# A gated delta-rule block on one core: taps of one position handed from VectorE to TensorE, sums of squares through narrow products, and a new order

## The chip, the core and the metric

The kernel runs on one core of one Trainium2 chip. The metric is device time in microseconds of one execution, lower is better; the profiled execution also gives a span, from the core's first to its last instruction. Five engines run side by side, each through its own instructions in program order, and wait on semaphores for each other: TensorE (PE, its weight loads are listed as PEld), VectorE (DVE), ScalarE (ACT), GpSimd (POOL) and SyncE (SP), which issues the DMAs here.

## The reference

A layer on x of 2048 tokens by 128, 8 heads, keys of 128, values of 32 per head, then a three-layer network of +1/-1 weights, each with a residual and a layer norm. Cut to what is computed:

```python
beta  = sigmoid(x @ Wb) * 2
alpha = exp(-exp(A_log) * softplus(x @ Wa + dt_bias))
q = l2norm(silu(causal_conv4(x @ Wq)))      # 8 heads x 128, four taps per channel
k = l2norm(silu(causal_conv4(x @ Wk)))
v = silu(causal_conv4(x @ Wv))              # 8 heads x 32
for each token t, each head:                # state: 32 x 128
    retained = state @ k_t
    state = alpha_t * (state - beta_t * outer(retained, k_t)) + beta_t * outer(v_t, k_t)
    o_t = state @ q_t
out = rmsnorm(o) * o_norm_w * silu(x @ Wg) @ Wo
x = layernorm(x + out)
h = [x, -x]; for (k, s) in layers: h = s * (h @ sign(k)), relu(h) * 2 between layers
x = layernorm(x + h)
```

## The kernel before

**Tiles and units.** Tokens go in batches of 256 (`BT`, 8 batches, numbered 0 to 7) for the projections and the norms, in tiles of 128 for the decay, the scores, the output and the network, and in chunks of 64 (`C`, 32 chunks, four per batch) for the recurrence. Per chunk the token loop is solved in blocks: the recurrence reads the state (`read`, `readq`), forms a right-hand side (`rhs`), multiplies it by the inverse of a triangular matrix per head (`solve`), and updates the state (`state`). PE multiplies `sol` by `keyd` into `recur_ps` (L1873), and DVE adds the decayed old state (L1574), 32 times, strictly one after another.

**Projections.** There are nine positions per batch: eight hold a head's keys and queries, the ninth the values. A position has two slots, each a `begin` or `proj` step of PE. For most positions the four taps of the convolution are folded into the weights: 4 taps x 3 half-precision parts = 12 products of 128x256 per slot (L1741 on `w_taps`), and ACT applies the silu. Positions in `APART` take only the newest tap on PE (3 products on `w_plain`); ACT copies the raw result out (L1203), scales it by the newest tap (L1206), and DVE adds the three older taps with six multiply-adds of 128x256 (L1466), after which ACT does the silu (L1216). Before, `APART` holds positions 6 and 7.

**Norms.** POOL squares every position (`sq`, L1091), and per pair of positions PE sums the squares over 128 channels (`norm2`, L1769): 16 products with `sq` as the stationary operand (64 columns of it) and a column of ones moving, so one result column each, in `bank7`. DVE takes a batch's 32 columns out (`logs`, L1445), ACT takes the logarithm, DVE forms `cneg`, POOL builds the decay argument, and from there come the decays (L1795), the scores (L1805) and the matrix that must be inverted.

**The inverse.** The triangular matrix goes by DMA through `scratch` in DRAM to a layout with one unit per partition (`xinv`, `unit`), DVE inverts it by 30 dependent pairs of instructions per batch (`prod` L1520 and `xinv` L1523, with L1511 clearing and setting the diagonal at both ends), and the blocks go back by DMA to `umat`.

**Order.** Nothing is scheduled by hand: `order` gives every step a nominal time, and `arrange` then plays a list scheduler. It knows how long each step occupies each engine (`WORK`), what it needs (`before`), what is urgent, and writes one fixed order for each engine. `fill_gaps` puts extra products without use (`fill`, L1941, 128x512) where the plan sees TensorE idle after the last projection, so that its clock is kept up. The semaphores are derived from these orders, so that a wrong duration costs waiting and nothing else. `WAITING` is the number of tiles whose layer-norm result (`xn`) can wait for the network.

## Time and profile before

| | before |
|---|---|
| median of 3 runs | 560.21 us (557.14 to 563.08) |
| the profiled execution | 564.01 us, its span 562.3 us |
| PE busy | 516.7 us (92%), 8092 instructions |
| DVE busy | 444.0 us (79%) |
| ACT busy | 276.5 us (49%) |
| POOL busy | 156.1 us (28%) |
| mean granted TensorE clock | 0.968 |

The profile names groups of instructions by line, engine and out<-in. A TensorE product of single-precision operands is listed as two entries, so x32 there is 16 products; half-precision products are one entry each, and so are transposes. Busy time of PE includes the modelled end of each product, so that a row's length is longer than the distance to the next row when products overlap. In the timeline this distance, from start to start, is what a group costs.

### The profile page before, as it was taken

The page shows a single profiled execution, that of the slowest core. Times are in us where ns is not written, and L with a number is a line of the kernel's source. Part 1 is how long each engine was busy: PE and PEld are TensorE (multiplying, and loading weights), DVE is VectorE, ACT ScalarE, POOL GpSimd, SP SyncE. Part 2 cuts the span into 40 slices and gives each one's busy share as a digit, 9 for nine tenths or more (in the row PEclk, how much of TensorE's full clock was granted, in tenths as well). Part 3 has the DMA queues.
Part 4 walks back from the last instruction along what each step waited for, and adds up shares of the span by engine and source line. Part 5 has one row for each costly group of instructions (what it writes and reads, how often), then busy time and mean ns, then how long its engine had stood idle before and what let it go on. Part 6 is the DMA issues. An engine that isn't in the chain of part 4 may idle for free.

```text
span 562.3 us, 19585 instructions
## 1 busy us (share of the span) xinstructions
PE 516.7 (92%) x8092; PEld 428.2 (76%) x8092; DVE 444.0 (79%) x1249; ACT 276.5 (49%) x557; POOL 156.1 (28%) x170
## 2 busy tenths in 40 slices
PE   2989889977999899999998899998999997999996
PEld 2877778865788788878887688787887793698774
DVE  3798387997698986699968995899698778687774
ACT  4434387346425447566655665486452241237332
POOL 2067854524323102321241323223321201001000
PEclk9999999999899899999998999899996999799999
DMA  7630003004204103300420042003200240110000
GB/s 220 179 87 3 2 1 76 3 15 76 35 3 77 35 2 68 64 7 3 82 48 3 11 76 47 2 11 70 52 3 7 46 82 5 27 29 9 17 10 16
DMA packets 83018, 22.61 MB, mean 40 GB/s; under 512 B 72561, under 2 KB 79985, under 8 KB 82929
## 3 DMA queue, kind: packets, MB, share of 16 engines
q1 hardware_dynamic: 82928, 21.36, 18.1%
q8 instruction: 64, 1.05, 0.8%
q14 instruction: 26, 0.20, 0.1%
HBM read 16.09 MB, written 5.24 MB: 38 GB/s over the span
## 4 chain that ended last, share of the span: by engine, by line
PE 54%; DVE 24%; issue 9%; POOL 4%; DMA 4%; SPq 3%; ACT 1%; DVEq 0%; POOLq 0%; ACTq 0%
PE bank L1741 14%; DVE prod L1520 7%; DVE xinv L1523 5%; PE bank L1925 4%; PE recur_ps L1873 4%; PE bank L1805 4%; PE bank L1941 4%; PE bank L1769 3%; PE recur_ps L1850 3%; PE recur_ps L1861 2%; PE recur_ps L1842 2%; PE recur_ps L1883 2%; DVE kq L1466 2%; POOL sq L1091 2%; DMA unit<-scratch 2%
## 5 line engine op out<-in xcount | busy, mean ns | idle before, releaser
L1741 PE MATMUL bank<-x,w_taps 128*128 128x256 f16 x1344 | 165.5, 279 | 2.9 <-ACT kq L1206 1.5
L1741 PEld LDWEIGHTS bank<-x,w_taps 128*128 128x128 f16 x1344 | 128.4, 99 | 25.9 <-ACT kq L1206 2.3
L1091 POOL TENSOR_TENSOR sq<-kq 128x512 f32<-128x512 f32 x64 | 71.8, 1134 | 130.1 <-PE bank L1769 56.0
L1523 DVE TENSOR_TENSOR xinv<-xinv,prod 128x30 f32<-128x30 f32 (+7 forms) x240 | 73.0, 304 | 8.2
L1520 DVE TENSOR_TENSOR prod<-xinv,unit 128x30 f32<-128x30 f32 (+7 forms) x240 | 72.4, 302 | 5.5
L1122 POOL TENSOR_TENSOR state_g<-state,decay_end 128x256 f32<-128x256 f32 x32 | 20.6, 645 | 172.0 <-DVE state L1574 172.0
L1466 DVE SCALAR_TENSOR_TENSOR kq<-raw,tap_of,kq 128x256 f32<-128x256 f32 x96 | 51.0, 588 | 0.1
L1210 ACT ACTIVATE kq<-bank 128x512 f32<-128x512 f32 x48 | 28.3, 594 | 45.0 <-PE bank L1741 44.8
L1330 ACT ACT_TABLE_LOAD x36 | 46.2, 1283 | 0.6
L1769 PEld LDWEIGHTS bank<-ones,sq 128*64 128x64 f32 x1024 | 33.3, 141 | 10.2 <-issue 6.2
L1769 PE MATMUL bank<-ones,sq 128*64 128x1 f32 x1024 | 35.9, 200 | 3.8 <-POOL sq L1091 3.6
L1873 PEld LDWEIGHTS recur_ps<-sol,keyd 64*128 64x128 f32 x512 | 31.6, 189 | 9.9 <-issue 9.1
L1873 PE MATMUL recur_ps<-sol,keyd 64*128 64x32 f32 x512 | 34.9, 276 | 2.3 <-issue 2.1
L1805 PE MATMUL bank<-kq 128*64 128x128 f32 x512 | 32.5, 277 | 2.1 <-DVE keyd L1545 2.1
L1941 PE MATMUL bank<-w 128*128 128x512 f16 x118 | 32.5, 420 | 0.0
L1925 PE MATMUL bank<-h,w 128*128 128x128 f16 x512 | 31.2, 219 | 0.9 <-DVE h L1650 0.8
L1805 PEld LDWEIGHTS bank<-kq 128*64 128x64 f32 x512 | 27.7, 137 | 5.2 <-issue 2.3
L1269 ACT ACTIVATE sol<-recur_ps 128x128 f32<-128x128 f32 x32 | 8.9, 277 | 45.0 <-PE recur_ps L1861 44.8
L1925 PEld LDWEIGHTS bank<-h,w 128*128 128x128 f16 x512 | 29.0, 98 | 2.4 <-issue 1.1
L1842 PE MATMUL recur_ps<-state,kq 128*64 128x32 f32 x512 | 21.8, 229 | 6.9 <-DVE state L1574 6.9
L1842 PEld LDWEIGHTS recur_ps<-state,kq 128*64 128x64 f32 x512 | 18.4, 143 | 12.7 <-DVE state L1574 9.2
L1650 DVE SCALAR_TENSOR_TENSOR h<-bank,h 128x512 f16<-128x512 f32 x32 | 21.9, 684 | 7.4 <-ACT h L1314 3.9
(155 smaller groups left out, 899.8 us busy)
## 6 DMA issues: line engine op xcount, KB each, us to landing
unit<-scratch SPq DMA_DIRECT2D x32, 128.0 KB, 2.8
scratch<-nmat SPq DMA_DIRECT2D x64, 32.0 KB, 1.7
xinv<-scratch SPq DMA_DIRECT2D x32, 64.0 KB, 2.6
scratch<-xinv SPq DMA_DIRECT2D x32, 64.0 KB, 2.2
umat<-scratch SPq DMA_DIRECT2D x64, 32.0 KB, 2.0
kq<-in_L_attn_conv_k SPq DMA_DIRECT2D x6, 256.0 KB, 6.9
kq<-in_L_attn_conv_q SPq DMA_DIRECT2D x6, 256.0 KB, 7.6
nmat<-in_L_attn_x SPq DMA_DIRECT2D x4, 256.0 KB, 4.3
```

Source lines behind the costliest of these rows:

```text
L1091: nc.gpsimd.tensor_tensor(sq[:, pos % 2, :].rearrange("p (n t) -> p n t", t=2 * C), src, src, ALU.mult).then_inc(sq_done, 1)
L1330: nc.scalar.preload_act_table_set(LN_EXP)
L1466: vec.scalar_tensor_tensor(out=kept, in0=raw[:, k, slot, j:j + BT].rearrange("p (n t) -> p n t", t=C), scalar=tap_of[:, 2 * k + slot, j:j ...
L1520: vec.tensor_tensor(cut, over(xinv[:, 0:rows, i], n), unit[:, i, i + 1:B].unsqueeze(1).to_broadcast([P, rows, n]), ALU.mult).then_inc(inv_ ...
L1523: vec.tensor_tensor(xinv[:, 0:rows, i + 1:B], xinv[:, 0:rows, i + 1:B], cut, ALU.add).then_inc(inv_step, 1)
L1741: last = mm(dst, w if pos in APART else w[:, j * P:(j + 1) * P], x16[:, x_part, b * BT + j:(b + 1) * BT + j], start=(j == js[0] and n == 0 ...
L1769: last = mm(norm_of(b)[side(hh), col:col + 1], sq[:, hh, (2 * n + w) * C:(2 * n + w + 1) * C], ones[:, :], start=True, stop=True)
L1805: last = mm(ps[side(hh), h * 2 * C:(h + 1) * 2 * C], chunk_k(s, HH * hh + h, i), both, start=True, stop=True)
L1842: last = mm(read_ps[side(hh), h * VD:(h + 1) * VD], chunk_k(s, HH * hh + h, i), state[:, c % 2, (HH * hh + h) * VD:(HH * hh + h + 1) * VD] ...
L1873: last = mm(state_ps[:, hh, h * VD:(h + 1) * VD], keyd[side(hh), c // 2 % 2, HH * a + h, :], sol[side(hh), h * VD:(h + 1) * VD], start=Tru ...
L1925: last = mm(ps[:, cols], w1[:, k, cols], h1[:, part, k * P:(k + 1) * P], start=(k == 0 and part == 0), stop=(k == 3 and part == 1))
L1941: mm(proj_bank[n % 2][:, :], w0[:, 0:P], w1[:, n % 4, :], start=True, stop=True)
```

## The change

It does four things.

1. `APART` becomes `(6,)`. Position 7 gets its four taps folded into the weights like most others. The two weight slots of position 7 are built at full width at the start, and two more tap vectors of 256 KB come in by DMA.
2. `norm2` has its operands exchanged. The squares now move (256 columns), and a selector of 32 columns with a one in a single column (`pick`) is stationary; four such products, one for each half and side, write four 32-partition groups of `bank7` and add up over the batch's pairs. At the batch's end a new step `rows` copies the sums out on ACT (`nrow`, 128x256) and turns them back with eight small products with the identity on PE. `logs` then reads the same 32 columns as before. There is one such area instead of two, so that the first pair of a batch waits until DVE has taken the batch before (`n2_max`).
3. The durations of `WORK`, the start times and the weight of `norm2` in the planner are other numbers, and pairs and squares are handed on in order of batches. All engines' orders change with them.
4. `WAITING` goes from 8 to 5. `read` of chunk 0 waits for `lnb_done`.

The core of the diff:

```diff
-WAITING = 8
+WAITING = 5
-APART = (6, 7)
+APART = (6,)
...
+        put(at(NSTEP) + 2.55, "rows", b, 0)
...
-    "norm2": (("pe", 1.1),),
-    "logs": (("pe", 0.0), ("dve", 0.2), ("act", 0.7)),
+    "norm2": (("pe", 0.55),),
+    "rows": (("act", 0.45), ("pe", 0.55)),
+    "logs": (("dve", 0.2), ("act", 0.7)),
...
-    "decay": (("pool", 2.3), ("pe", 0.95), ("dve", 0.7), ("act", 0.9)),
+    "decay": (("pool", 2.4), ("pe", 1.1), ("dve", 0.7), ("act", 0.9)),
...
+            def rows(b):
+                act.wait_ge(n2_done, max(pair_use[b, h] for h in range(HH)) + 1)
+                if b >= 1:
+                    act.wait_ge(rows_sel, b)
+                nc.scalar.activation(nrow[:, :], norm_rows, ACT.Copy).then_inc(rows_out, 1)
...
             def norm2(b, h):
-                if logs_before[b, h] > 0:
-                    pe.wait_ge(n2_max, logs_before[b, h])
+                if b >= 1:
+                    pe.wait_ge(n2_max, b)
                 pe.wait_ge(sq_done, 2 * pair_use[b, h] + 2)
+                for hh in range(2):
+                    for w in range(2):
+                        n = 2 * hh + (1 - w if hh == 0 else w)
+                        last = mm(norm_rows[B * n:B * (n + 1), :], pick[:, HH - 1 - h:HH - 1 - h + B],
+                                  sq[:, hh, :].rearrange("p (n w t) -> p n w t", w=2, t=C)[:, :, w, :],
+                                  start=(h == pairs_of[b][0]), stop=(h == pairs_of[b][-1]))
+                last.then_inc(n2_done, 1)
+
+            def rows(b):
+                pe.wait_ge(rows_out, b + 1)
                 for n in range(CPB):
-                    for w in range(2):
-                        for hh in range(2):
-                            col = (1 - w if hh == 0 else w) * TPB * H + n * HH + h
-                            last = mm(norm_of(b)[side(hh), col:col + 1],
-                                      sq[:, hh, (2 * n + w) * C:(2 * n + w + 1) * C], ones[:, :], start=True, stop=True)
-                last.then_inc(n2_done, 1)
+                    for hh in range(2):
+                        last = mm(norm_cols[side(hh), :].rearrange("p (w n h) -> p w n h", w=2, h=HH)[:, :, n, :],
+                                  nrow[:, n * C:(n + 1) * C],
+                                  ident[:, :].rearrange("p (g r) -> p g r", r=B)[:, 2 * hh:2 * hh + 2, 0:HH], start=True, stop=True)
+                last.then_inc(rows_sel, 1)
```

Counted over the whole program, PE has 1536 products on `w_taps` (1344 before), 48 on `w_plain` (96), 128 narrow products on `pick` instead of 512 on `ones`, 64 new ones on `nrow`, and 121 fills (118). DVE has 48 multiply-adds of L1466's kind (96). ACT has 77 table loads (71).

What the new order does is seen at three places. The first is TensorE where the sums of squares end, batch 7's last `norm2`. Before:

```order
L1788 MATMUL bank<-ident,vT 128x128 x4
L1825 MATMUL bank<-umat,z 32x32 x16
L1769 MATMUL bank<-ones,sq 64x1 x16
L1861 MATMUL recur_ps<-rhs,umat 64x32 x8
L1941 MATMUL bank<-w 128x512 x13
L1892 MATMUL bank<-ident,o_t 128x128 x2
L1941 MATMUL bank<-w 128x512 x7
L1873 MATMUL recur_ps<-sol,keyd 128x32 x8
L1795 MATMUL bank<-g_tri,same_chunk 128x512
```

And in the changed kernel (its L1787 is the new `norm2`, L1796 is `rows`, L1903 is what L1873 was, L1971 the fill):

```order
L1760 MATMUL bank<-x,w_taps 128x256 x12
L1787 MATMUL bank<-sq,pick 32x256 x4
L1903 MATMUL recur_ps<-sol,keyd 128x32 x8
L1936 MATMUL bank<-ident,xn 128x128
L1760 MATMUL bank<-x,w_taps 128x256 x12
L1796 MATMUL bank<-ident,nrow 64x2x4 x8
L1872 MATMUL recur_ps<-state,kq 64x32 x8
L1945 MATMUL bank<-xh,w 128x128 x8
L1860 MATMUL bank<-ident,kq 128x128 x4
L1922 MATMUL bank<-ident,o_t 128x128 x2
```

Before, 21 state products stand ahead of the last sums and 20 fills follow soon; now 23 stand ahead of `rows`, projections still stand between, and three fills follow later.

The second is VectorE within the last inverse (batch 7). Before, chunk 24's state update and other work stand between its pairs:

```order
L1574 TENSOR_TENSOR state<-recur_ps,state_g 128x256
L1520 TENSOR_TENSOR prod<-xinv,unit 128x120
L1523 TENSOR_TENSOR xinv<-xinv,prod 128x10x12
L1520 TENSOR_TENSOR prod<-xinv,unit 128x110
L1523 TENSOR_TENSOR xinv<-xinv,prod 128x10x11
L1520 TENSOR_TENSOR prod<-xinv,unit 128x110
L1523 TENSOR_TENSOR xinv<-xinv,prod 128x11x10
L1520 TENSOR_TENSOR prod<-xinv,unit 128x99
L1523 TENSOR_TENSOR xinv<-xinv,prod 128x11x9
L1553 TENSOR_TENSOR gpk<-recur_ps,decay_kq 128x128
L1559 TENSOR_TENSOR rhs<-nv,gpk 128x128
```

In the changed kernel chunk 25's update and its successor's right-hand side stand ahead of it, and its 60 instructions and the clears at both ends stand together (the first are shown):

```order
L1593 TENSOR_TENSOR state<-recur_ps,state_g 128x256
L1644 TENSOR_TENSOR x<-bank,xres 128x128
L1634 BN_STATS stats<-x 128x6
L1636 BN_AGGR mv<-stats 128x2
L1572 TENSOR_TENSOR gpk<-recur_ps,decay_kq 128x128
L1578 TENSOR_TENSOR rhs<-nv,gpk 128x128
L1530 MEMSET xinv 64x16 x2
L1539 TENSOR_TENSOR prod<-xinv,unit 128x30
L1542 TENSOR_TENSOR xinv<-xinv,prod 128x30
```

What moved is the recurrence out of the inverse, most of it to a place ahead of it.

The third is TensorE while that inverse runs. Before, 32 fills in a row, then the products on chunk 24's state:

```order
L1941 MATMUL bank<-w 128x512 x32
L1842 MATMUL recur_ps<-state,kq 64x32 x8
L1883 MATMUL recur_ps<-sol,amat 64x32 x8
L1850 MATMUL recur_ps<-state,kq 64x32 x8
L1941 MATMUL bank<-w 128x512 x4
```

In the changed kernel there are 79, after chunk 25, and chunk 26's state product comes behind them:

```order
L1891 MATMUL recur_ps<-rhs,umat 64x32 x8
L1880 MATMUL recur_ps<-state,kq 64x32 x8
L1971 MATMUL bank<-w 128x512 x79
L1955 MATMUL bank<-h,w 128x128 x32
L1903 MATMUL recur_ps<-sol,keyd 128x32 x8
```

The fills of several places have become one row of them, one step of the recurrence later.

## Rows read from the trace of the kernel before

**Rows 1.** The page, sections 1 and 2: busy us; granted clock in 40 slices, tenths.
```profile
PE 516.7 (92%) x8092; PEld 428.2 (76%) x8092; DVE 444.0 (79%) x1249; ACT 276.5 (49%) x557; POOL 156.1 (28%) x170
PEclk9999999999899899999998999899996999799999
```
**Rows 2.** Windows by stage: start:end, length, busy per engine (instructions), clock, DMA share, GB/s.
```profile
0.00:95.00 95.00, 78.17 (x947) 66.23 (x948) 67.53 (x113) 50.51 (x94) 48.65 (x58) 1.00 0.31 81
95.00:155.00 60.00, 52.41 (x719) 42.19 (x719) 46.98 (x125) 30.91 (x51) 24.00 (x23) 0.97 0.20 36
155.00:430.00 275.00, 263.11 (x4526) 225.13 (x4524) 233.60 (x716) 150.71 (x290) 71.36 (x75) 0.97 0.18 34
430.00:465.00 35.00, 35.00 (x596) 27.43 (x596) 26.59 (x83) 11.59 (x35) 5.09 (x6) 0.94 0.28 53
465.00:490.00 25.00, 21.29 (x153) 11.54 (x152) 19.76 (x73) 3.04 (x6) 2.16 (x3) 0.80 0.07 12
490.00:562.00 72.00, 66.72 (x1170) 55.70 (x1166) 49.56 (x142) 29.71 (x83) 4.83 (x7) 0.99 0.07 17
```
**Rows 3.** Chain of work that ended last, in order of time: start us, us, what.
```profile
84.70 1.90 PE bank L1805 x32
87.95 0.91 PE bank L1769 x32
...
193.46 2.74 PE bank L1741 x24
...
304.24 1.03 PE bank L1769 x32
...
323.59 1.05 PE bank L1795 x2
```
**Rows 4.** Groups by line with shapes: busy us, mean ns, idle before.
```profile
L1466 DVE SCALAR_TENSOR_TENSOR kq<-raw,tap_of,kq 128x256 f32<-128x256 f32 x96 | 51.0, 588 | 0.1
...
L1403 DVE SCALAR_TENSOR_TENSOR dec<-umat,kq 128x512 f32<-128x512 f32 x12 | 14.0, 1182 | 1.9 <-DMA kq<-in_L_attn_conv_q 1.2 <-DMA kq<-in_L_attn_conv_k 0.5
...
L1412 DVE TENSOR_TENSOR w_taps<-dec,w_taps 128x512 f16<-128x512 f32 x14 | 12.8, 915 | 0.0
```
**Rows 5.** Who waited for whom, PE, 95 to 430 us: us in total, times, longest.
```profile
PE recur_ps L1842 <- DVE state L1574: 3.5, 5, 1.7
PE bank L1805 <- DVE keyd L1545: 2.1, 1, 2.1
PE bank L1795 <- POOL g_tri L1106: 2.0, 1, 2.0
PE bank L1832 <- ACT gate L1222: 1.8, 1, 1.8
```
**Rows 6.** Timeline of PE: start us, length us, what, number of entries.
```profile
417.12 1.10 PE L1769 MATMUL bank<-ones,sq 128*64 128x1 f32 x32
...
428.13 1.87 PE L1769 MATMUL bank<-ones,sq 128*64 128x1 f32 x32
429.94 1.06 PE L1861 MATMUL recur_ps<-rhs,umat 64*64 64x32 f32 x16
```
**Rows 7.** Timeline of PE at one step of the recurrence late in the program.
```profile
488.09 1.08 PE L1873 MATMUL recur_ps<-sol,keyd 64*128 64x32 f32 x16
489.10 0.71 PE L1900 MATMUL bank<-wo,oT 128*128 128x128 f32 x4
489.74 0.66 PE L1842 MATMUL recur_ps<-state,kq 128*64 128x32 f32 x16
490.33 0.62 PE L1915 MATMUL bank<-xh,w 128*128 128x128 f16 x8
```
**Rows 8.** Windows at two stretches with the clock at its lower level.
```profile
424.00:430.00 6.00, 6.00 (x108) 5.42 (x107) 4.78 (x15) 1.51 (x5) 0.96 (x1) 0.50 0.05 14
...
476.00:482.00 6.00, 5.46 (x64) 3.88 (x66) 5.55 (x21) 0.00 (x0) 0.61 (x1) 0.50 0.00 1
```
**Rows 9.** Timeline of DVE: sums taken, last scores, last inverse's start and end, chunk 25.
```profile
430.05 0.19 DVE L1445 TENSOR_SCALAR lnn<-bank 128x32 f32<-128x32 f32 x1 [0.96 <-PE bank L1769]
...
450.35 0.41 DVE L1501 TENSOR_TENSOR amat<-bank,dec 128x256 f32<-128x256 f32 x1
...
464.50 0.22 DVE L1511 MEMSET xinv<- 64x16 f32 x2 [2.03 <-DMA unit<-scratch]
...
485.87 0.22 DVE L1511 MEMSET xinv<- 64x16 f32 x2
...
489.22 0.42 DVE L1574 TENSOR_TENSOR state<-recur_ps,state_g 128x256 f32<-128x256 f32 x1 [3.13 <-PE recur_ps L1873]
```

More of the change, by code:

```diff
@@ L62 @@
 LEAD = 84.0
-URGENT = {"solve": 6.0, "state": 6.0, "read": 6.0, "gpq": 6.0, "decay": 40.0, "scores": 40.0, "logs": 40.0, "cneg": 40.0,
+URGENT = {"solve": 6.0, "state": 6.0, "read": 6.0, "gpq": 6.0, "decay": 40.0, "scores": 40.0, "rows": 40.0, "logs": 40.0, "cneg": 40.0,
           "norm2": 20.0, "units": 40.0, "turn": 10.0, "cross1": 10.0, "cross2": 10.0, "blocks": 30.0, "block": 30.0,
@@ L292 @@
 FIRST = 11.0
-GATES_READY = 17.0
-WEIGHTS = 48.0
+GATES_READY = 20.7
+WEIGHTS = 56.0
 HOP = 0.15
-WARMTH = {"begin": 1.44, "proj": 1.44, "scores": 1.0, "state": -0.2, "cross1": -0.4, "cross2": -0.4, "norm2": -0.75, "keys": 0.3,
+WARMTH = {"begin": 1.44, "proj": 1.44, "scores": 1.0, "state": -0.2, "cross1": -0.4, "cross2": -0.4, "norm2": 0.1, "keys": 0.3,
           "vals": 0.3, "gate": 0.72, "mid": 1.79, "up": 0.45, "down": 0.45, "mix": 0.5, "turn_o": 0.15, "decay": 0.2}
@@ L328, in before @@
     at = (name, engine)
-    if name in ("begin", "proj", "curve", "norm2", "logs") and step in earlier:
+    if name in ("begin", "proj", "curve", "norm2", "rows", "logs") and step in earlier:
         for eng, other in earlier[step].get(engine, ()):
@@ L360, in before @@
     elif at == ("scores", "pe"):
-        need("pe", "logs", chunk // CPB, 0)
+        need("pe", "rows", chunk // CPB, 0)
     elif at == ("scores", "dve"):
@@ L395, in before @@
     elif at == ("keys", "pe"):
-        need("pe", "logs", chunk // CPB, 0)
+        need("pe", "rows", chunk // CPB, 0)
     elif at == ("keys", "dve"):
@@ L423, in before @@
         of_chunk("dve", "state", chunk - 1)
-        need("pe", "logs", chunk // CPB, 0)
+        need("pe", "rows", chunk // CPB, 0)
     elif at == ("read", "dve"):
@@ L487, in arrange @@
     nominal = {st[1:]: st[0] for st in steps}
[L488 removed]
+    earlier, last_proj, last_pair, pools, projs, pairs, rows, logs = {}, None, None, [], [], [], [], []
     for st in sorted(steps):
@@ L552, in length @@
         if step[0] in ("begin", "proj") and step[2] in APART:
-            work += {"pe": -1.05, "act": 1.15 if step[1] > 0 else 0.85, "pool": -1.1}[engine]
+            work += {"pe": -1.0, "act": 1.15 if step[1] > 0 else 0.85, "pool": -1.1}[engine]
         if step[0] == "invert":
@@ L619, in fill_gaps @@
     pe = orders["pe"]
-    last = max(n for n, (_, step) in enumerate(pe) if step[0] in ("begin", "proj", "norm2"))
+    last = max(n for n, (_, step) in enumerate(pe) if step[0] in ("begin", "proj", "norm2", "rows"))
     out, n = pe[:last + 1], 0
@@ L1331, in _ @@
                 loaded = table
-                if name == "logs":
+                if name == "rows":
+                    rows(s)
+                elif name == "logs":
                     logs(s)
@@ L1839, in read @@
                     pe.wait_ge(state_done, c)
+                else:
+                    pe.wait_ge(lnb_done, 1)
                 for h in range(HH):
@@ L1949, in _ @@
                     cum()
+                elif name == "rows":
+                    rows(s)
                 elif name == "gate":
```

64 lines of the change are left out of this document (36 added, 28 removed).

## The prediction

> **What bounds the kernel now.** I read busy time first: TensorE 516.7 of 562.3 us, VectorE 444.0, the others far less [rows 1]. Then the stages [rows 2]. From 155 to 430 us PE is busy 263.11 of 275 us and DVE 233.60, so the projections' stage is bound by PE, with DVE close behind and stopping it now and then. PE names DVE in waits of 3.5 us (the state), 2.1 us (`keyd`) and smaller ones, and POOL and ACT in waits of 2.0 and 1.8 us [rows 5]; with the smaller rows it is 11.6 us for DVE and 5.4 us for the other two from 95 to 430 us. The granted clock is 0.97 in that stretch, and just ahead of 430 us it is 0.50 for six microseconds, the lower of TensorE's two levels (1.2 of 2.4 GHz); there a step of L1769 covers 1.81 us from start to start, against 1.03 us elsewhere [rows 3, 6, 8].
>
> After 430 us the picture is another one. DVE takes batch 7's sums at 430.05, the last scores end at 450.76, the last inverse starts at 464.50 and ends at 486.09, chunk 25's state comes at 489.22, and the span ends at 562.3 [rows 9]. From 465 to 490 us PE has next to nothing but fills; DVE sets the pace, with 19.76 us of 25. From 490 on, PE is busy 66.72 of 72 us [rows 2], part of it fills. So what counts is (a) when the last sums are there, which PE's work ahead of them sets, and (b) how long the chain from there to the end is.
>
> **Work added and removed on TensorE.** A `w_taps` product costs 2.74/24 = 0.114 us [rows 3]. 192 more are +21.9 us; 48 fewer on `w_plain` at 0.11 are -5.3 us. The old `norm2` costs 1.03 us per step [rows 3], 32 steps, -33.0 us. The new one isn't in the trace, and here I have to bound it. A full-width single-precision product of 512 columns takes 1.05 us, 0.0021 us per column (L1795) [rows 3]. Sixteen half-width products of 128 columns, 2048 columns, would be 4.2 us one after another, and take 1.90 us (L1805) [rows 3]: products that write different halves of the partitions run two at a time, as many as there are groups. A new step has 4 x 256 = 1024 columns: 2.1 us one by one, 1.0 us in pairs, 0.5 us if all four groups run at once. I take 0.55 us, because the row that it is nearest to shows as much overlap as its width allows; both other values stay for the range. 32 steps are +17.6 us. `rows` has 8 products of eight columns, half of an old `norm2`, 0.55 us, and +4.4 us for eight batches. The sum for PE is +21.9 - 5.3 - 33.0 + 17.6 + 4.4 = **+5.6 us**, all of it ahead of the last sums. So PE, the engine that binds, gets more work, not less.
>
> The Trainium skill (TensorE: Matmul & The Clock Gate, section Measured speedup vs the span model) gives 2.38 for three column tiles and 3.07 for four row tiles of 512 columns. By 3.07 a step would be an estimated 2.1/3.07 = 0.68 us and the sum 4 us worse; no row here shows four groups. The skill's TensorEngine Tiling (Array Packing), section Instruction Overhead, speaks against the exchange of operands: a product with one column costs as much as one with 60, so that one column is cheap, and 256 columns are not.
>
> **Work removed and added elsewhere.** DVE loses 48 multiply-adds at 51.0/96 = 0.53 us, 25.5 us in all, all ahead of the last sums [rows 4]. At the start it builds two slots at full width, 1.18 + 0.92 us each instead of some 0.53 + 0.59 [rows 4], +2.0 us, in a stage where PE is fed by these weights; I take +2 us for the start (nothing to +4: the batches' sums also get a hop more, PE to ACT to PE to DVE, about 1.3 us, which only counts where nothing else is ready). ACT gets eight copies and six table loads and loses 39 instructions of position 7's path. It is busy 49% [rows 1], and I cost it at nothing; if it were in the way, six loads are under 8 us. The two added DMAs of 256 KB queue at the start on SP ahead of nothing that waits: DVE waited 1.7 us in total for such taps [rows 4], which bounds them. `WAITING` 5 costs nothing as long as the network runs less than five tiles behind; what stands behind a waiting `ln1` on DVE would be the state updates.
>
> **Ahead of the last sums.** I multiplied PE's order, row by row, by the start-to-start time of each kind of row. Ahead of batch 7's last sums stand 376.8 us before, and 388.9 us now: the 5.6 us, and 6.5 us because two more steps of the recurrence stand there (23 state products instead of 21, about 3.2 us each: 1.02 for L1873, 0.59 for L1842 and for each of the three others like it [rows 7]). That is **+12.1 us**. The rest of the 430.05 us, 53.3 us, is start and waits. Counted in the same way it was 18 us at the step of L1769 that ends at 88.9 us [rows 3] and grew by 35 us from there; of this, 17.0 us are named waits of PE, and the clock's loss is about as much as 3% of the 335 us from 95 to 430, 10 us [rows 2]. By chunk 19 DVE's order now has 28 us less ahead, and PE's not more, so I take half of DVE's 11.6 us away, and two fifths of the clock's 10 us, as the one-column products, the sparsest on PE, are gone: 5.8 + 3.8 = **-9.6 us**.
>
> **Behind the last sums.** Before it is 562.3 - 430.05 = 132.2 us. Now: from the sums to the last scores PE has 17 us of work, then the way through `scratch` as before, 464.50 - 450.76 = 13.7 us [rows 9]: about 32 us, against 34.4. The inverse took 21.6 us with nine other DVE instructions among it, 3.8 us by their means; now none stands within it, and all that is left is its own pairs: 18 us. DVE has under 24 us of work between sums and inverse, so it is not late. Behind the inverse six state updates are left, chunk 26 first, instead of seven: from chunk 25's update to the end it was 72.7 us, for 66.8 us of PE's rows with fills; from chunk 26's it is 59.8 us of rows, at the same ratio 65, and 4 us lead up to it, a little more than the 3.1 before, since the 79 fills (19.5 us) run out some 3 us before the inverse ends and the clock may fall, as at 476 us [rows 8]: 69 us. 32 + 18 + 69 = 119 us, **-13.2 us**.
>
> **The sum.** +12.1 + 2.0 - 9.6 - 13.2 = -8.7 us, a span of 553.6 against 562.3. The profiled execution took 564.0 us, 3.8 above the median of the runs, 560.2; taking the same 8.7 off the median gives **551.5 us**, 1.6% faster. The terms of it are uncertain by: the start 0 to +4, the waits 0 to -20, the tail -6 to -16, the narrow step 0.43 to 1.0 us (-4 to +14).
>
> **Rivals.**
> *The waits don't shrink.* PE is the bound, and a new order has its own misfits: the one sum area makes each batch's first `norm2` wait for DVE, and the squares on POOL behind it. With the -9.6 gone it is 561.1 us, and with half of it gone 556.3: within 1%. For it: PE's load rises, and 263 of 275 us is nearly full. Against it: the named waits are mostly on DVE.
> *The narrow products don't overlap by four.* In pairs, a step costs 1.0 us and the sum is 0.45 x 32 = +14.4: 565.9 us, slower by 1.0%. One after another, 2.1 us, +50 us, near 600. It decides from 1.0 us a step. For it: the trace has no four-way case. Against it: L1805's pairs overlap fully. A step on TensorE would then show it directly.
> *The change doesn't do what it says*: DVE's relief arrives where DVE wasn't late, and the sums' hop through ACT delays each batch's scores and inverse; with the tail's gain halved too, 561.1 + 6.6 = about 568. For it: PE's waits for DVE end at the state, at `keyd` and the like, none at a multiply-add of L1466 [rows 5]. Against it: the tail's gain is written into the order.
> *More than I take*: all of DVE's waits go and the tail runs at its work: 551.5 - 5.8 - 3 = 543 us.
>
> **How the numbers follow.** A chance of 0.53 for the forecast with the stronger form (543 to 554.6), 0.28 for the waits that stay (to 565.8), 0.11 for the narrow products in pairs or worse, 0.08 for the last. A measurement here can tell about 1%. So faster by over 1% is 0.53, within 1% is 0.28, slower is 0.19. The likeliest case's own range is 543 to 557; since cases of both signs count, the range that holds the time 8 times in 10 is 542 to 567.
>
> **What the changed profile would show.** The new `norm2` groups have a start-to-start time of 0.5 to 0.6 us (else the second rival). DVE busy falls to about 420 us, and PE stays at 515 to 522. The last sums are taken at 432 to 438 us (388.9 + 53.3 + 2.0 - 9.6 = 434.6). The last inverse lasts 18 us without a break, its start 32 us behind the sums, and chunk 26's update comes within 4 us of its end. The clock is above 0.97 on average. PE's waits for DVE between 95 and 430 us are under 8 us. Wrong would be: sums later than 445 us, or a tail of 128 us and more.

## The result and the profile after

The changed kernel takes 556.57 us (median of 12 runs, 553.51 to 558.49) against 561.71 us of 12 runs of the kernel before (557.14 to 567.99). The ratio is 0.9907 with a 95% interval of 0.9881 to 0.9933: 0.9% faster, clear of noise, but just within the 1% that I called no change. I had forecast 551.5 us, 1.6% faster. The profiled execution's span is 556.7 us against 562.3, 5.6 us less where I had 8.7; both profiled executions are about 2 us above the median of their kernel. In this document a median is of all runs of a kernel, while a ratio and its interval leave out the slow ones, those more than 1.5% above the fastest run of their kernel.

The page of the changed kernel, its lines of busy time and of the granted clock, as [rows 1] shows them of before:

```profile
PE 519.7 (93%) x7599; PEld 416.4 (75%) x7599; DVE 425.8 (76%) x1201; ACT 277.4 (50%) x540; POOL 155.5 (28%) x171
PEclk9999999999999799997999999999979999999999
```

PE has 3.0 us more, DVE 18.2 us less. The clock has three dips (7) in its row instead of six (four 8s, a 6 and a 7). The windows by stage (busy per engine, clock, DMA share, GB/s), with the borders put where the last sums, the inverse's start and its end lie now; they answer to [rows 2]:

```profile
0.00:95.00 95.00, 83.22 (x846) 65.48 (x848) 59.66 (x96) 51.38 (x90) 52.20 (x63) 1.00 0.32 86
95.00:155.00 60.00, 56.64 (x749) 44.52 (x744) 47.60 (x139) 26.89 (x48) 20.40 (x20) 1.00 0.21 36
155.00:439.00 284.00, 268.72 (x4209) 219.89 (x4206) 234.07 (x710) 154.79 (x287) 71.36 (x76) 0.96 0.19 35
468.00:486.00 18.00, 18.00 (x126) 8.95 (x125) 15.65 (x67) 0.71 (x3) 0.00 (x0) 1.00 0.02 5
486.00:556.00 70.00, 64.50 (x1100) 52.98 (x1098) 48.66 (x137) 28.36 (x79) 4.49 (x6) 0.99 0.10 20
```

Up to 155 us PE does 139.9 us of busy time where it did 130.6: it stands still less. From 155 us to the sums the clock is 0.96, no better than the 0.97 of before. The milestones on DVE (chunk 0's state, the last sums, the last scores, the inverse's start and end, chunk 26's state), the counterpart of [rows 9]:

```profile
146.34 0.42 DVE L1593 TENSOR_TENSOR state<-recur_ps,state_g 128x256 f32<-128x256 f32 x1
...
439.66 0.19 DVE L1464 TENSOR_SCALAR lnn<-bank 128x32 f32<-128x32 f32 x1 [0.43 <-PE bank L1796]
...
456.94 0.41 DVE L1520 TENSOR_TENSOR amat<-bank,dec 128x256 f32<-128x256 f32 x1
...
468.36 0.22 DVE L1530 MEMSET xinv<- 64x16 f32 x2
...
485.69 0.22 DVE L1530 MEMSET xinv<- 64x16 f32 x2
...
491.09 0.41 DVE L1593 TENSOR_TENSOR state<-recur_ps,state_g 128x256 f32<-128x256 f32 x1
```

And TensorE at the last new `norm2` and `rows`, where [rows 6] shows the old form:

```profile
435.82 0.64 PE L1787 MATMUL bank<-sq,pick 128*32 128x256 f32 x8
436.39 1.08 PE L1903 MATMUL recur_ps<-sol,keyd 64*128 64x32 f32 x16
...
438.98 0.64 PE L1796 MATMUL bank<-ident,nrow 128*64 128x8 f32 x16
```

A new `norm2` covers 0.57 us from start to start, the median of all 32 too. The tail behind the last sums is 556.7 - 439.66 = 117.0 us, 15.2 less than before. The last sums come 9.6 us later than before. The difference of the two, 5.6 us, is what the span lost.

### The profile page after: what moved, and what is told of

It reads as the page before. It is cut to its first block, busy times and chain, and to the rows that moved or that the text cites. A ratio compares the mean times of both kernels' runs of the same rounds, so it can differ in the third digit from the quotient of the medians.

```text
span 556.7 us, 18527 instructions
## 1 busy us (share of the span) xinstructions
PE 519.7 (93%) x7599; PEld 416.4 (75%) x7599; DVE 425.8 (76%) x1201; ACT 277.4 (50%) x540; POOL 155.5 (28%) x171
## 4 chain that ended last, share of the span: by engine, by line
PE 48%; DVE 28%; issue 9%; SPq 7%; DMA 4%; ACT 3%; POOL 1%; DVEq 0%; POOLq 0%; ACTq 0%
PE bank L1760 14%; DVE prod L1539 8%; DVE xinv L1542 7%; PE bank L1955 4%; PE recur_ps L1903 4%; PE bank L1833 3%; PE recur_ps L1880 2%; PE recur_ps L1891 2%; PE recur_ps L1872 2%; PE recur_ps L1913 2%; DMA unit<-scratch 2%; PE bank L1860 2%; DVE w_taps L1431 1%; SPq L997 1%; PE bank L1971 1%
## 5 line engine op out<-in xcount | busy, mean ns | idle before, releaser
L1760 PE MATMUL bank<-x,w_taps 128*128 128x256 f16 x1536 | 190.6, 279 | 3.4 <-ACT kq L1220 1.8
L1760 PEld LDWEIGHTS bank<-x,w_taps 128*128 128x128 f16 x1536 | 146.8, 99 | 36.3 <-issue 7.4
L1101 POOL TENSOR_TENSOR sq<-kq 128x512 f32<-128x512 f32 x64 | 68.6, 1083 | 141.0 <-ACT kq L1220 83.1
L1542 DVE TENSOR_TENSOR xinv<-xinv,prod 128x30 f32<-128x30 f32 (+7 forms) x240 | 76.2, 317 | 8.2
L1539 DVE TENSOR_TENSOR prod<-xinv,unit 128x30 f32<-128x30 f32 (+7 forms) x240 | 70.1, 292 | 5.8
L1220 ACT ACTIVATE kq<-bank 128x512 f32<-128x512 f32 x56 | 33.2, 596 | 52.1 <-PE bank L1760 51.9
L1903 PE MATMUL recur_ps<-sol,keyd 64*128 64x32 f32 x512 | 35.5, 279 | 6.2 <-issue 6.2
L1903 PEld LDWEIGHTS recur_ps<-sol,keyd 64*128 64x128 f32 x512 | 32.1, 191 | 12.0 <-issue 10.5
L1669 DVE SCALAR_TENSOR_TENSOR h<-bank,h 128x512 f16<-128x512 f32 x32 | 21.9, 686 | 13.3 <-ACT h L1331 9.2
L1485 DVE SCALAR_TENSOR_TENSOR kq<-raw,tap_of,kq 128x256 f32<-128x256 f32 x48 | 27.4, 629 | 1.7 <-ACT kq L1216 1.7
L1971 PE MATMUL bank<-w 128*128 128x512 f16 x121 | 27.9, 379 | 0.0
L1518 DVE SCALAR_TENSOR_TENSOR nmat<-bank,dec 128x256 f32<-128x256 f32 x32 | 13.5, 422 | 15.7 <-PE bank L1833 14.5
L1116 POOL TENSOR_TENSOR g_tri<-g,tri 128x512 f32<-128x512 f32 x16 | 17.7, 1106 | 27.2 <-DVE dec L1504 27.2
```

The lines of the kernel that those rows point to most:

```text
L1101: nc.gpsimd.tensor_tensor(sq[:, pos % 2, :].rearrange("p (n t) -> p n t", t=2 * C), src, src, ALU.mult).then_inc(sq_done, 1)
L1220: nc.scalar.activation(batch_of(b, HEADS[pos]), ps, ACT.Silu, scale=1 / W_SCALE).then_inc(silu_done, 1)
L1485: vec.scalar_tensor_tensor(out=kept, in0=raw[:, k, slot, j:j + BT].rearrange("p (n t) -> p n t", t=C), scalar=tap_of[:, 2 * k + slot, j:j ...
L1539: vec.tensor_tensor(cut, over(xinv[:, 0:rows, i], n), unit[:, i, i + 1:B].unsqueeze(1).to_broadcast([P, rows, n]), ALU.mult).then_inc(inv_ ...
L1542: vec.tensor_tensor(xinv[:, 0:rows, i + 1:B], xinv[:, 0:rows, i + 1:B], cut, ALU.add).then_inc(inv_step, 1)
L1760: last = mm(dst, w if pos in APART else w[:, j * P:(j + 1) * P], x16[:, x_part, b * BT + j:(b + 1) * BT + j], start=(j == js[0] and n == 0 ...
```

## What stops TensorE in the changed kernel

Who waited for whom, PE, 95 to 430 us, in total, times, longest, beside [rows 5]:

```profile
PE recur_ps L1903 <- issue: 5.4, 5, 2.9
PE recur_ps L1872 <- DVE state L1593: 3.2, 5, 1.2
PE recur_ps L1891 <- DVE rhs L1578: 2.2, 4, 0.8
PE bank L1823 <- DVE keyd L1564: 1.6, 2, 1.3
PE bank L1945 <- issue: 1.3, 1, 1.3
```

With the smaller rows DVE is named in 10.2 us. The two rows "issue" have no releaser, and the timeline gives them one. Here is the place with the longest stop, chunk 20 (all engines; start, length):

```profile
403.10 0.66 PE L1880 MATMUL recur_ps<-state,kq 128*64 128x32 f32 x16
...
408.47 1.04 POOL L1101 TENSOR_TENSOR sq<-kq 128x512 f32<-128x512 f32 x1 [4.63 <-ACT kq L1220]
408.51 1.15 DVE L1539 TENSOR_TENSOR prod<-xinv,unit 128x128 f32<-128x128 f32 x1
408.65 0.86 PE L1808 MATMUL bank<-wg,x 128*64 128x128 f16 x24
...
410.29 1.26 POOL L1108 TENSOR_TENSOR gate<-gate,onw 128x512 f32<-128x512 f32 x1 [0.78 <-ACT gate L1232]
410.33 1.36 DVE L1542 TENSOR_TENSOR xinv<-xinv,prod 128x120 f32<-128x120 f32 x1
...
412.00 0.29 DVE L1586 TENSOR_TENSOR gpq<-recur_ps,decay_kq 128x128 f32<-128x128 f32 x1
...
412.39 1.92 PE L1903 MATMUL recur_ps<-sol,keyd 64*128 64x32 f32 x16 [2.88 <-issue]
```

In the code the state product waits for three things: `sol`, `keyd` and DVE's `gpq` (made from `readq`'s result, L1586; both it and the state product use one bank of `recur_ps`). `readq` (L1880) was done at 403.8, `sol` and `keyd` by 406.9, but DVE took the inverse's pairs first and came to `gpq` at 412.00; PE goes on 0.1 us behind its end. At chunk 8 it is the same: `gpq` ends at 248.90, PE goes on at 249.00 after 1.42 us. The three other waits of this row are 0.24 to 0.48 us long, and in each PE also goes on 0.1 us behind the end of `gpq`. At 181.69 PE waits for `xh` (L1662, DVE), which ends at 181.59. So DVE stops PE for 10.2 + 5.4 + 1.3 = 16.9 us in this stretch, not under 8. I had read "issue" as nobody's in the kernel before too, where it was 1.7 us.

Two more things are in these rows. Two inverse instructions that take 0.28 us elsewhere took 1.15 and 1.36 us here; each began 0.04 us behind a GpSimd product and ended 0.1 to 0.2 us behind it. And at each of three stops (a stop is a time in which TensorE stands still and waits) the clock falls to its lower level (windows of 8 us at the stops that end at 181.69, 249.00 and 412.39):

```profile
182.00:190.00 8.00, 8.00 (x94) 6.27 (x91) 7.31 (x25) 4.37 (x8) 2.04 (x2) 0.57 0.01 2
250.00:258.00 8.00, 8.00 (x78) 6.29 (x77) 7.47 (x27) 3.67 (x5) 1.66 (x2) 0.57 0.01 2
412.00:420.00 8.00, 7.61 (x99) 6.42 (x100) 7.36 (x26) 1.26 (x5) 0.61 (x1) 0.62 0.04 11
```

The clock is at 0.50 from 182.5 to 189.4, from 250.8 to 257.6 and from 411.2 to 418.0 us; the third time it falls while PE still waits. Each is 6.8 us long, and length times missing share of the clock ("by share" from here on) is 3.4 us each. There is no other low clock ahead of the sums, so this is all of it, 10.2 us. Theory W: a late `gpq` stops PE, and the stop costs again as much or more by the clock. Its rivals are in the expectations.

## Experiments on the stops

The kernels are the changed kernel with one edit. "Clock" is the mean over all runs of a kernel; it was 0.978 for the changed kernel and 0.962 to 0.966 for the kernel before, which ran beside each group of experiments. Ratios are to the kernel before on the same chip; they compare better across experiments than the medians do, since the kernel before had medians of 560.6 to 564.1 us there.

**e1, `gpq` moved.**

```diff
...
+    for c in (8, 20):
+        behind(("o", (c - 1) // CPG, (c - 1) % CPG), ("read", c // CPG, c % CPG))
+        behind(("gpq", c // CPG, c % CPG), ("o", (c - 1) // CPG, (c - 1) % CPG))
+    behind(("split", 0, 0), ("conv", 4, (6, 0)))
```

> The changed kernel with three local moves in VectorE's order and nothing else: for chunks 8 and 20 the output sum (L1606) and `gpq` (L1586) come straight behind the chunk's `rhs` instead of nine inverse steps later, and the half-precision split `xh` (L1662) of tile 0 comes behind one multiply-add of L1485 instead of two. Theory W (late `gpq` stops TensorE, and each stop of over 1.2 us brings about 3.4 us of lost clock behind it): the stops of 1.42, 2.88 and 1.27 us go, and with them the three stretches at clock 0.50 near 184, 252 and 414 us: 5.6 + 10.2 us at most; some comes back in other stops, so 541 to 549 us, the last sums at 425 to 432 us. Rival R (the clock falls for another reason, only the stops themselves count): 551 to 553 us, the three low stretches stay. Rival S (VectorE's time is what binds, so its other work is late instead): 556 us, the stops come back elsewhere.

Measured: 552.97 us, ratio 0.9804 (0.9735 to 0.9874), clock 0.994. The three stops and their low stretches are gone, but PE now stops 1.91 us at the read of chunk 9, 1.74 at `mid` of tile 0 and 0.95 at `down` of tile 5 (two products of the network), for DVE's work that was pushed back. All waits of PE from 155 us to the sums are 15.2 us, against 15.1. Three low stretches came up elsewhere, at 159.9, 173.6 and 255.5 us, but each is half as long as the old ones: 5.1 us by share instead of 10.2. So the stops only changed their place, as rival S has it; what was gained is clock. W's time was not reached. The time is at the upper edge of R's range, but R said that the old low stretches would stay, and they did not.

**e2, the stops filled.** Products without use ahead of the three stops; the waits are as they were.

```diff
+            WARM = {("up", 0, 0): (4, 0, 1, 9), ("state", 1, 0): (5, 0, 1, 10), ("state", 2, 4): (7, 3, 0, 22)}
...
+                for k in range(count):
+                    mm(proj_bank[n % 2][:, slot * BT:(slot + 1) * BT], w0[:, 0:P], w1[:, k % 4, 0:BT], start=True, stop=True)
```

> The changed kernel with 9, 10 and 22 products without use (128x256, half precision, about 0.11 us each) put on TensorE ahead of the three places at which it stops (1.27 us at 180, 1.42 at 248, 2.88 at 409 us), written where the next projection will overwrite them. TensorE is then busy in the stop, but waits as long. Theory W: the stops cost the same, but the low clock behind them is gone, 3.4 us each: 546 to 550 us. Rival R (the clock falls for another reason than the stop): 556 to 558 us, with the three low stretches still there. Rival T (the added products themselves delay what follows, since the stop is elsewhere or shorter in most executions): 557 to 561 us.

Measured: 552.97 us, ratio 0.9796 (0.9727 to 0.9866), clock 0.997; the profiled execution has a span of 549.1. TensorE at chunk 20, and the three windows behind the filled stops:

```profile
403.49 2.58 PE L1984 MATMUL bank<-w 128*128 128x256 f16 x22
406.44 1.08 PE L1903 MATMUL recur_ps<-sol,keyd 64*128 64x32 f32 x16 [0.38 <-issue]
```

```profile
181.00:189.00 8.00, 7.06 (x121) 5.75 (x119) 7.28 (x24) 4.96 (x10) 2.04 (x2) 1.00 0.01 2
247.00:255.00 8.00, 8.00 (x120) 6.85 (x119) 7.47 (x26) 4.88 (x8) 1.66 (x2) 1.00 0.01 2
407.00:415.00 8.00, 8.00 (x162) 6.93 (x160) 7.50 (x25) 4.27 (x10) 1.51 (x2) 1.00 0.05 13
```

From the first filler to the state product it is 2.95 us, as long as the old stop, and the clock stays at 1.00 in all three. The clock over a whole run was 0.993 to 1.000 in the four runs, above every one of the changed kernel's twelve (0.964 to 0.989). TensorE standing still caused these three low stretches: this part of W is shown. One other is left in this execution, from 297.0 to 300.4 us, behind a stop of 1.01 us. The size of the gain is less than forecast, and the time lies in none of the three ranges: the ratio fell by 0.011, 6 us, where the clock rose by 0.018, which is 10 us of time by share. Why the rest is not won was not tried.

**e3, the weight of the output norm folded into `wo`**, so that L1108 has no product.

```diff
...
-                nc.gpsimd.tensor_tensor(both, both, onw[:, :].unsqueeze(1).to_broadcast([P, 2 * H, VD]), ALU.mult
-                                        ).then_inc(gate_done, 1)
+                if b == 0:
+                    nc.gpsimd.tensor_scalar(wo[:, :, :], wo[:, :, :], onw[:, 0:1], None, ALU.mult).then_inc(gate_done, 1)
...
```

> The changed kernel with the output norm's weight multiplied into `wo` once, so that GpSimd's eight products `gate<-gate,onw` (1.27 us each) are gone; all orders else as they were. At 245.4, 355.9 and 410.3 us a VectorE instruction of the inverse that began beside such a product took 1.25 to 1.36 us instead of 0.28. If the product on GpSimd is what stretches them, VectorE's instructions there take 0.28 us, `gpq` of chunks 8 and 20 is about 1 us earlier, TensorE's stops shrink from 1.42 to 0.4 and from 2.88 to 1.9 us, and theory W gives 2 us, or 5.5 us if the first low stretch goes with it: 551 to 555 us. If the stretch has another cause, the durations stay and it is 556 to 557 us.

Measured: 550.58 us, ratio 0.9779 (0.9688 to 0.9871), clock 0.986, just faster than the range I gave. The same place as above, chunk 20:

```profile
401.63 1.04 POOL L1102 TENSOR_TENSOR sq<-kq 128x512 f32<-128x512 f32 x1 [4.63 <-ACT kq L1219]
401.67 1.15 DVE L1538 TENSOR_TENSOR prod<-xinv,unit 128x128 f32<-128x128 f32 x1
...
403.50 0.28 DVE L1541 TENSOR_TENSOR xinv<-xinv,prod 128x120 f32<-128x120 f32 x1
...
404.10 0.29 DVE L1585 TENSOR_TENSOR gpq<-recur_ps,decay_kq 128x128 f32<-128x128 f32 x1
...
404.49 1.08 PE L1902 MATMUL recur_ps<-sol,keyd 64*128 64x32 f32 x16 [1.81 <-issue]
```

The instruction that took 1.36 us takes 0.28; the one beside `sq` still takes 1.15. The stop shrinks from 2.88 to 1.81 us and the low clock at it from 3.4 to 1.7 by share; at chunk 8 the stop shrinks from 1.42 to 0.39 us and no low stretch follows. At 181 us the stop is as long as before and its low stretch half as long, and a new one, 3.4 us long, stands at 361.7, behind a stop of 0.75 us that had none in the changed kernel. So how long the clock stays low at a given stop, and if it falls there at all, differs from kernel to kernel.

On the other question: a GpSimd product on data in SBUF, once it runs, holds up this DVE product until it ends. The Trainium skill (SBUF — State Buffer, section Who interferes with whom) says that a DVE instruction with two inputs in SBUF contends with a GpSimd instruction that reads SBUF. The trace agrees: 1.15 and 1.36 us beside 0.28. Behind the building of the weights at the start, 57 DVE instructions of the changed kernel that overlap with one of GpSimd's are over 0.3 us longer than the median of their form, 40 us in all, 21 of it beside `sq`; counted in the same way it was 65 and 44 us before. That is 9% of DVE's busy time, and I had not seen it.

**f1, e3 with all stops of 0.6 us and more filled**, and **f2**, the same with e1's moves.

```diff
+            WARM = {("read", 0, 1): 6, ("read", 0, 2): 9, ("solve", 0, 3): 6, ("mid", 0, 0): 6, ("down", 0, 0): 6, ("read", 1, 0): 5,
+                    ("split", 0, 3): 4, ("turn_o", 1, 3): 3, ("solve", 2, 1): 6, ("up", 0, 0): 9, ("state", 1, 0): 3, ("state", 2, 4): 13}
```

> The folded output weight of e3 together with products without use (128x256, half precision, 0.11 us each, 76 in all, 8.7 us) on TensorE ahead of the twelve steps before which it stopped for 0.6 us and more in the profiles of after, e1, e2 and e3 (reads of chunks 1, 2 and 8, the solves of chunks 3 and 17, `up` and `mid` and `down` of tile 0, `split` of tile 3, `turn_o` of tile 7, the state products of chunks 8 and 20). They fill about 70% of each stop. Theory W: no low clock is left ahead of the last sums (e3 had 5.5 us of it there, as time times the missing share of the clock), and since a clock at half speed costs about that: e3's 550.6 less 4 to 5 us = 545 to 547 us, mean clock over 0.995. If the added products delay more than they save: 550 to 554 us, at a clock as high.

> As f1, with e1's three moves in VectorE's order instead of the products ahead of `up` of tile 0 and the state products of chunks 8 and 20, and with products ahead of the read of chunk 9, `down` of tile 5 and the read of chunk 21, where e1 had stopped for 1.91, 0.95 and 0.72 us. In e1 the moves removed stops of 5.6 us and brought 1.91, 1.74 and 0.95 back at the work that they delayed. If the moves are worth anything beside the clock, this is 1 to 3 us faster than f1: 543 to 545 us. If the work that they push back costs as much: 545 to 548 us, the same as f1.

Measured: f1 546.19 us, ratio 0.9724 (0.9676 to 0.9773), clock 0.995; f2 546.99 us, ratio 0.9735 (0.969 to 0.9779), clock 0.999. f1 is as forecast by W, and the moves add nothing that can be told apart: what they pull forward pushes other work back. f1 beats both kernels, 2.8% faster than before. Its window from 155 us to its last sums:

```profile
155.00:425.00 270.00, 266.49 (x4277) 219.23 (x4275) 227.98 (x706) 154.52 (x287) 65.61 (x72) 1.00 0.20 37
```

Its profiled execution has one low stretch ahead of the sums, from 11.6 to 25.2 us, and is still the fastest of the six, 544.46 us; chunk 0's state comes at 144.6 us, no later than the 145.2 of e2. That early the low clock cost nothing that shows.

## Experiments on the parts of the change

| | parts of the change | median us | ratio to before (95%) | clock | last sums at | tail |
|---|---|---|---|---|---|---|
| before | none | 561.71 | 1 | 0.964 | 430.1 | 132.2 |
| d1 | position 7 | 569.45 | 1.0092 (1.0049 to 1.0135) | 0.967 | 435.0 | 127.8 |
| d2 | `norm2` and `rows` | 561.07 | 0.9962 (0.9921 to 1.0002) | 0.961 | 427.3 | 133.2 |
| d3 | numbers | 568.66 | 1.0108 (1.0061 to 1.0156) | 0.949 | | |
| d4 | position 7, `norm2` | 569.27 | 1.0112 (1.0031 to 1.0193) | 0.974 | 442.3 | 125.2 |
| n1 | both, and the start times of the numbers | 562.49 | 0.9990 (0.9955 to 1.0026) | 0.958 | 428.8 | 131.3 |
| e4 | `norm2`, numbers | 561.70 | 0.9963 (0.9919 to 1.0007) | 0.948 | 434.8 | 127.5 |
| after | all | 556.57 | 0.9907 (0.9881 to 0.9933) | 0.978 | 439.7 | 117.0 |

Sums and tail are of the profiled execution, read as in [rows 9]. None are given for d3, whose profiled execution took 577.6 us, 9 us above its median. d1's is the fastest of its ten (564.6 us, clock 0.983), so that its two numbers add up to some 5 us less than in a middling run.

**d1**, before with:

```diff
-WAITING = 8
+WAITING = 5
-APART = (6, 7)
+APART = (6,)
```

> The kernel before with position 7's taps folded into the weights (and WAITING 5, since the weights need the room) and no other part. TensorE +16.6 us, VectorE -25 us. By the steps of my prediction: +16.6 ahead of the last sums, +2 at the start, -9.6 waits and clock, tail about -3 (25 state updates ahead of the inverse instead of 24): +6, 567 us. If the relief of VectorE is worth more (waits and clock of 20 us gone): 556 us.

It is 569.45 us: the first alternative in its time (567). The steps are less clear: in the profiled execution the sums are 5.0 us later, where the steps give 9, and the tail is 4.4 us shorter, where I had 3. **d2**, the new sums of squares with the old positions and numbers (and `WAITING` 7, for room):

```diff
-WAITING = 5
+WAITING = 7
-APART = (6,)
+APART = (6, 7)
-    "begin": (("pe", 1.43),),
+    "begin": (("pe", 1.4),),
...
-WEIGHTS = 56.0
+WEIGHTS = 48.0
```

> The new `norm2` and `rows` with the old positions 6 and 7 and the old durations of the planner (WAITING 7, for room). TensorE has 13 us less ahead of the last sums (32 x 0.46 less, 8 x 0.57 more, and what moved), the tail's order is about the old one (14 other VectorE instructions within the inverse). TensorE binds: 561.7 - 13 + 2 for VectorE's share = 548 to 552 us. If VectorE holds TensorE back as soon as TensorE has less work: 556 to 561 us.

561.07 us, the second alternative: by my count 13 us of TensorE's work are gone, the last sums come 2.7 us earlier, and no time that can be told apart is won. Taking work off the busiest engine did not help here. Its clock took most of the room: in the profiled execution the low clock ahead of the sums is 18.8 us by share, 9.8 in the kernel before. **d3**, before with the new `WORK`, `GATES_READY` and `WEIGHTS` (and chunk 0's `read` waiting for `lnb_done`), and **d4**, the changed kernel with the old numbers, of which the start times are:

```diff
...
-GATES_READY = 20.7
-WEIGHTS = 56.0
+GATES_READY = 17.0
+WEIGHTS = 48.0
...
```

> The kernel before with the planner's new durations and start times only (and chunk 0's `read` waiting for `lnb_done`). The work is the same; three instead of seven other VectorE instructions stand within the last inverse. The tail gets 3 to 6 us shorter, the rest is as before: 555 to 559 us. If the new order misfits elsewhere (more waits ahead of the sums): 561 to 566 us.

> The changed kernel with the planner's old durations and start times. By the count TensorE has 5.1 us less ahead of the last sums (21 state products instead of 23), and the tail has one update more behind the inverse and five other instructions within it: tail 117 + 7.5 + 2 = 126 us against 117, sums 5 us earlier: +4 us, 559 to 562 us. If the order is worth nothing: 556 to 557 us; if the new durations are what gave the whole gain: 562 us or more.

568.66 us and 569.27 us, both slower than I gave as likeliest. d4's tail is 125.2 us, where I had 126, but its sums came at 442.3 instead of 434.7. The numbers cost 1.1% with the old computation and are worth 2.0% with the new one (d4's interval alone is 0.8% to either side). **n1**, d4 with the new start times:

```diff
-GATES_READY = 17.0
-WEIGHTS = 48.0
+GATES_READY = 20.7
+WEIGHTS = 56.0
```

> The changed kernel with the planner's old durations (`WORK`) but its new start times (GATES_READY 20.7, WEIGHTS 56). The old numbers all together gave 569.3 us, the new ones 556.6. If the gain of the numbers lies in the start times: 556 to 559 us. If it lies in the durations: 566 to 570 us. By the plan's order: 382.5 us of TensorE's work ahead of the last sums (386.1 in the changed kernel), 22 state products, three other VectorE instructions within the last inverse and one more update behind it, so that the tail should be 5 to 8 us longer than the changed kernel's 117 us, and the sums 3.6 us earlier: 560 us if nothing else differs.

562.49 us, between the two: by the ratios the start times are worth 1.2 of the numbers' 2.0%, the durations 0.8, and the intervals are too wide to tell this from half and half. Its sums are 11 us earlier than those of the changed kernel and its tail 14 us longer; in the tail stand 12.8 us of low clock by share, against 1.1. Two windows of this tail:

```profile
448.00:456.00 8.00, 7.94 (x230) 7.29 (x226) 6.99 (x21) 4.84 (x12) 1.84 (x2) 1.00 0.45 90
456.00:469.60 13.60, 13.60 (x137) 10.40 (x135) 10.25 (x36) 3.81 (x10) 0.78 (x2) 0.50 0.12 28
```

Here the clock falls at 456.0 us although TensorE was busy 7.94 of the 8 us ahead and had no stop of 0.2 us or more there; e4's fall at 508.5 us is another such case. So theory W does not explain every low stretch. What makes the clock fall at these two was not tried.

**e4**, the changed kernel with position 7 back on DVE, and **f3**, e4 with the folding and fillers of f1.

```diff
-APART = (6,)
+APART = (6, 7)
```

> The changed kernel with positions 6 and 7 both kept on VectorE's taps, as before: it takes back the first part of the change alone. TensorE loses 16.6 us of work (192 - 48 products), VectorE gets 48 multiply-adds of 0.53 us, 25 us. By the count of my prediction TensorE has 366 us of work ahead of the last sums instead of 386. If TensorE binds and waits for VectorE grow by 6 to 10 us only: 545 to 552 us, faster than the changed kernel, which would mean that the position's move is a loss. If VectorE's relief is what lets TensorE run (the reason for which my forecast took half of its waits away): 556 to 562 us, with waits of PE for DVE of 20 us and more and more low clock.

> e4 (positions 6 and 7 both on VectorE, new `norm2`, new numbers) with the treatment of f1: the output weight folded into `wo`, and products without use ahead of the nine steps at which e4's TensorE stopped (`decay` and `keys` of tile 0, `norm2` of batch 3, `cross1` of tile 2, reads of chunks 13 and 16, the state products of chunks 8, 16 and 20); not at the state product of chunk 2 and `up` of tile 0, where no free place to write to was found. It asks whether the move of position 7 to TensorE pays beyond the clock: f1 (546.2 us) has 16.6 us more of TensorE's work and 24 us less of VectorE's. Theory P (the move pays only by fewer stops and the clock they cost): e4 had the last sums at 434.8 us with 25.2 us of low clock ahead of them; about 15 of it goes, and 3 with the folding, so sums at 417 and 544 us in all, not slower than f1. Rival Q (VectorE, busy 445 us, makes TensorE wait whatever its clock): sums at 423 to 428 us and a tail of 127, 550 to 556 us, slower than f1.

e4 is 561.7 us: the second alternative in its time. With 16.6 us less of TensorE's work it is 0.6% slower than the changed kernel by the ratios (3 us; 5 by the medians, which are from different groups of runs), and the two intervals just overlap. Its waits of PE, 95 to 434 us:

```profile
PE recur_ps L1903 <- issue: 8.4, 4, 3.1
PE recur_ps L1872 <- DVE state L1593: 3.6, 4, 2.3
```

The waits are not the 20 us and more that I had put there (DVE is named in 5.6 us, 14.7 us with "issue"), but the clock from 155 us to the sums is 0.93, 19 us by share, against 10 in the changed kernel. f3 takes most of that away (0.98) and is still at 555.62 us (548.21 to 558.43), ratio 0.9820 (0.9758 to 0.9883), where f1 has 0.9724 (0.9676 to 0.9773): rival Q's time, though the two intervals just overlap. The largest part of the difference is at the start. Chunk 0's state on DVE in f3, and in f1:

```profile
154.18 0.41 DVE L1592 TENSOR_TENSOR state<-recur_ps,state_g 128x256 f32<-128x256 f32 x1
```

```profile
144.59 0.42 DVE L1592 TENSOR_TENSOR state<-recur_ps,state_g 128x256 f32<-128x256 f32 x1
```

The first state is 9.6 us later in f3, the stretch from there to the last sums 5.9 us shorter, and the tail 4.0 us longer; together this is the 7.7 us between the two spans. In two other pairs the first state is also later with position 7's taps on DVE: 152.3 in e4 against 146.3 in the changed kernel, 153.8 before against 147.1 in d1. But with the old numbers and the new `norm2` it is the other way round: 149.8 in d2 and 152.0 in d4, where a stop of TensorE of 4.5 us ends at 121.5 us. So the taps delay the first state by 6 to 10 us in three pairs of four, and the order can undo it. f3 is not a clean twin of f1 either: two of its stops could not be filled, and one filler waited 2.10 us itself.

## Why the prediction was right or wrong, point by point

- **TensorE's work, +5.6 us**: right in its uncertain terms. `norm2` is 0.57 us (0.55), `rows` 0.57 (0.55), PE busy 519.7 us (515 to 522). A small slip stands beside it: a step of the recurrence is 1.02 + 4 x 0.59 = 3.4 us by my own rows, not 3.2, which makes the work ahead of the sums 0.3 us more. By the Trainium skill (TensorE: Matmul & The Clock Gate, section Measured speedup vs the span model), with its 3.07 for four row tiles, a `norm2` would have been an estimated 0.68 us; against my estimate of 2.1 us one by one, the four column groups run 2.1 / 0.57 = 3.7 times as fast. The rival of pairs falls. The objection that I took from the Trainium skill (TensorEngine Tiling (Array Packing), section Instruction Overhead) was misread: if one column costs as much as 60, the old step of 16 products costs an estimated 960 columns by that page and the new one has 1024, so that the two would be about level one by one. No row here tests the 60; measured are 1.03 us for the old step and 0.57 for the new.
- **DVE busy about 420 us**: it is 425.8. The count of instructions was right. The multiply-adds of the taps took 51.0 - 27.4 = 23.6 us less, where I had 25.5, and some 3 us more are spread over many small groups. The stretch beside GpSimd is not the reason: there was no more of it than before.
- **The tail, -13.2 us**: right in its parts, it is -15.2. The start of the inverse is 28.7 us behind the sums (32), the inverse 17.6 us (18), from its end to the program's 70.8 us (69). Chunk 26's update is 5.2 us behind the inverse's end, where I had said within 4.
- **The start, +2 us, and waits and clock, -9.6 us**: this is the step that failed, in size and in place. The last sums are at 439.66, behind my 432 to 438. All that is no work ahead of them is 439.66 - 388.9 = 50.8 us against 53.3: -2.5, where I had -7.6. Counting the order up to chunk 0's state as in the prediction, 125.6 us of work stand there against 122.3, and it comes 7.4 us earlier: 10.7 us of standing still are gone by then. From there to the sums TensorE has 8.8 us more work (12.1 - 3.3) and takes 17.0 us longer: 8.2 us are lost again. So DVE's relief came at the start (d1, with position 7 alone, has its first state 6.7 us earlier), where I had taken 2 us of cost, and none of it in the long stretch, where I had halved the waits. There the waits for DVE did not shrink: 16.9 us with those under "issue", against 11.6 + 1.7 = 13.3 before. The order decides: at chunks 8 and 20 `gpq` began six to eight microseconds behind the end of its `readq`, and the profile put this wait under "issue". The clock's loss ahead of the sums is 10.2 us against 9.8, not two fifths less: all of it stands at three stops that e2 could fill, and doing without the one-column products did not lower it.
- **The rival "the waits don't shrink"** is what happened from 155 us on; its time with half of the 9.6 us gone was 556.3 us, against 556.6 measured. I gave it 0.28. "A new order has its own misfits" is what the traces show, but the misfit that I named for it is not the one: in the changed kernel no wait of PE ahead of a `norm2` reaches the rows of waits, and the named waits are for DVE's `gpq`, state, `rhs` and `keyd`. That the total agrees to 0.3 us is luck in part: the tail came out 2 us better than forecast, and the gain at the start and the loss behind it, 10.7 and 8.2 us, were neither of them foreseen. In sum the gain was three fifths of the forecast, and the likeliest case, in which the waits shrink, did not come about.

## What to carry to other kernels

A planned order and the computation under it have to be measured together: each part of this change alone, or without the numbers, was level or up to 1.1% slower, and all together were 0.9% faster. Whether the new numbers fit this computation, or are one lucky order among many, is not shown; no run changed them at random. When TensorE is the busiest engine, look first at where it stands still and what the clock does behind it: filling twelve short stops and taking a product off GpSimd brought 10 us, twice what the whole change did. Nor does a misfit of the order cost waiting and nothing else: at some stops the clock falls on top of it. A wait named "issue" is to be followed in the timeline to the semaphores that the code names there: here all five at the state product ended 0.1 us behind the end of `gpq`.

## What the runs showed of the hardware

- At stops of TensorE of 1.27, 1.42 and 2.88 us the clock fell to its lower level for 6.8 us each, 3.4 us by share, and stayed there though TensorE was busy again; filled with useless products the same waits left the clock at 1.00 (e2). Not each stop does it: one of 1.20 us ahead of 159.6 us has no low stretch behind it in the changed kernel, and has one, 3.4 us long, in e1. Nor does each fall need a stop: in n1 the clock fell at 456.0 us behind 8 us with TensorE busy 7.94 of them.
- Over 65 executions of the kernel before, beside the experiments, time and mean clock go together (correlation -0.74): from 557.4 us at a clock of 0.981 to 569.5 at 0.951, a slope of 2.1 us for 0.01. About half of the spread between runs of this kernel (0.74 squared) goes with how often the clock fell.
- A GpSimd product on SBUF stretches a DVE product of 0.28 us to 1.15 to 1.36 us when it begins just ahead of it (e3).
